# A linear-attention kernel: v and the turned sums in one PSUM bank, the state in one bank per half, head blocks exchanged, and a reordered prologue

### Which function is being tuned?

```python
h = noisy_gated_patches(x)                 # 16 x 64 image tokens of 128, from 256 pixels each
h = concatenate([h, txt], axis=1)          # 576 tokens in each of 16 sequences
a = layernorm(h)
q = (elu(a @ Wq + bq) + 1) / sqrt(E)       # 8 heads of E = 16
k = elu(a @ Wk + bk) + 1
v = a @ Wv + bv
lam = 0.9 + 0.1 * sigmoid(a @ Wd + bd)     # one decay for each head and token
cum = clip(cumsum(log(lam)), -50, 50)
qd, kd = q * exp(cum), k * exp(-cum)
num = qd @ cumsum(outer(kd, v))            # causal, with a running state
den = qd @ cumsum(kd) + 1e-6
o = (num / den) @ Wo + bo
h = h + o * rsqrt(mean(o * o) + 1e-8) * norm_scale
h = h + ffn(layernorm(h))                  # leaves its input unchanged where no opcode is marked
```

### What was edited?

The turned sums `oT`, the output projection `o`, and v with the cumulated decays now lie in one PSUM bank (`bankV`), and the bank `bankT` is gone; `bankST` has one bank for each half. ScalarE copies v to SBUF (`vs`), from which VectorE makes `vp`. `make_v`, `turn`, `project` and `cumulate` wait for different events, as the diff shows. The addition to the state is one block of four products instead of two blocks of two. For the second half (the second sequence) the two blocks of four heads are written to exchanged partitions, so its products with the state and its turn use the other two quarters of the array. The turn is done in two parts, with the masked products of the second tile between them. In the prologue the column sums and row products come first, the noisy weights are made one layer at a time, the third gate product precedes the second inner product, the third Mish and the table load come before the loop, the first group's q blocks of tile 0 are made by a masked product on VectorE (a new constant `own`), and the rows are loaded earlier.

```diff
@@ -157,14 +157,14 @@
...
-        st_ps = bankST[:, 0:2 * SB].rearrange("p (b n) -> p b n", b=2)
-        oT_ps = bankT[:, 0:GT]
-        o_ps = bankT[:, 0:GT].rearrange("p (t n) -> p t n", t=TILES)
-        sum_ps = bankST[:, 0:QKVD]
-        row_ps = {n: bankN[:, 0, a:a + w] for n, (a, w) in ROW.items()}
-        gate_ps = [bankT, bankS[:, 0, :], bankN[:, 0, :]]
-        inner_ps = [bankX, bankS[:, 1, :], bankN[:, 1, :]]
-        himg_ps = [bankV, bankST, bankT]
+        st_ps = bankST[:, :, 0:SB]
+        oT_ps = bankV[:, 0:GT]
+        o_ps = bankV[:, 0:GT].rearrange("p (t n) -> p t n", t=TILES)
+        sum_ps = bankST[:, 0, 0:QKVD]
+        row_ps = {n: bankST[:, 1, a:a + w] for n, (a, w) in ROW.items()}
+        gate_ps = [bankS[:, 0, :], bankN[:, 0, :], bankS[:, 0, :]]
+        inner_ps = [bankS[:, 1, :], bankN[:, 1, :], bankS[:, 1, :]]
+        himg_ps = [bankV, bankST[:, 0, :], bankV]
...
@@ -221,11 +222,11 @@
 
             sp.dma_start(cols[:], cols_in).then_inc(cols_sem, 16)
             sp.dma_start(eo[:], eo_in[0:1, :].broadcast_to([P, 2 * D])).then_inc(cols_sem, 16)
+            sp.dma_start(rows[:], rows_in).then_inc(rows_sem, 16)
             sp.dma_start(w12[:], noisy_w).then_inc(n_sem, 16)
             sp.dma_start(sw12[:], noisy_sw).then_inc(n_sem, 16)
             load_pixels(0)
             sp.dma_start(wts[:], wts_in).then_inc(wts_sem, 16)
-            sp.dma_start(rows[:], rows_in).then_inc(rows_sem, 16)
             sp.dma_start(cst[:], cst_in).then_inc(cst_sem, 16)
 
             def load_text(g):
@@ -264,9 +265,10 @@
                         sp.wait_ge(s_sc, TILES * (n - 2))
                     else:
                         sp.wait_ge(s_zero, 1)
+                    x0 = P if n == 0 else 0
                     for h4 in range(HB):
-                        sp.dma_start(qbd[n % GROUPS][h4::HB, h4, :],
-                                     q[n % GROUPS][h4::HB, :]).then_inc(s_qbd[n % GROUPS], 16)
+                        sp.dma_start(qbd[n % GROUPS][h4::HB, h4, x0:],
+                                     q[n % GROUPS][h4::HB, x0:]).then_inc(s_qbd[n % GROUPS], 16)
                 if 0 <= m - 1:
                     store(m - 1)
                 if 0 <= c and c + 3 < N_GROUPS:
@@ -303,20 +305,20 @@
                                    start=True, stop=True)
                 mm.then_inc(s_hps, 1)
 
+            pe.wait_ge(s_const, 1)
+            pe.wait_ge(rows_sem, 16)
+            pe.matmul(bankST[:, 1, 0:3 * D], all_ones[0:2, :], rows[:, 0:3 * D], start=True, stop=True).then_inc(s_rows, 1)
+            pe.matmul(sum_ps, all_ones[0:2, :], rows[:, 3 * D:], start=True, stop=False)
+            pe.wait_ge(wts_sem, 16)
+            pe.matmul(sum_ps, minus_ones[:, :], wts[:, 0:QKVD], start=False, stop=True).then_inc(s_colsum, 1)
             pe.wait_ge(s_noise, 1)
             image_gate(0)
+            pe.wait_ge(s_noise, 2)
             image_inner(0)
-            pe.wait_ge(s_const, 1)
-            pe.wait_ge(wts_sem, 16)
-            pe.matmul(sum_ps, minus_ones[:, :], wts[:, 0:QKVD], start=True, stop=False)
-            pe.wait_ge(rows_sem, 16)
-            pe.matmul(sum_ps, all_ones[0:2, :], rows[:, 3 * D:], start=False, stop=True).then_inc(s_colsum, 1)
-            pe.matmul(bankN[:, 0, 0:3 * D], all_ones[0:2, :], rows[:, 0:3 * D], start=True, stop=True).then_inc(s_rows, 1)
             image_h(0)
             image_gate(1)
+            image_gate(2)
             image_inner(1)
-            pe.wait_ge(s_parts, 2)
-            image_gate(2)
             pe.wait_ge(cst_sem, 16)
 
             def scores(g, j):
@@ -324,8 +326,11 @@
                 r = g % GROUPS
                 if T == 0:
                     pe.wait_ge(s_small, 1)
+                    pe.wait_ge(s_qfirst, 1)
+                    pe.wait_ge(s_u, 3)
                 if j == 0:
                     pe.wait_ge(s_k, g + 1)
+                if T == 1 or (j == 0 and T > 0):
                     pe.wait_ge(s_qbd[r], 16 * HB * (g // GROUPS + 1))
                 if T > 0:
                     pe.wait_ge(s_A, T)
@@ -343,18 +348,21 @@
...
+            def rows_of(half, hh):
+
+                x = hh if half == 0 else 1 - hh
+                return slice(C * x, C * x + C)
+
...
-                        mm = pe.matmul(den[C * hh:C * hh + C, :, :, E], eps_i[tok, tok],
+                        mm = pe.matmul(den[rows_of(half, hh), :, :, E], eps_i[tok, tok],
...
@@ -371,8 +379,8 @@
...
-                        mm = pe.matmul(nd_ps[ch, half, SB * j:SB * j + SB], q[r][ch, x0:x0 + C], S[j][ch, half, :],
-                                       start=False, stop=False, skip_group_check=True)
+                        mm = pe.matmul(nd_ps[rows_of(half, hh), half, SB * j:SB * j + SB], q[r][ch, x0:x0 + C],
+                                       S[j][ch, half, :], start=False, stop=False, skip_group_check=True)
...
@@ -387,51 +395,53 @@
...
-                            mm = pe.matmul(nd_ps[C * hh:C * hh + C, half, c0:c0 + W1E], A[j][tok, hh, h4, :],
+                            mm = pe.matmul(nd_ps[rows_of(half, hh), half, c0:c0 + W1E], A[j][tok, hh, h4, :],
                                            vp[r][tok, j, HB * hh + h4, :], start=False, stop=(h4 == HB - 1),
...
-            def add_state(g, j, half):
+            def add_state(g, j):
                 T = TILES * g + j
                 r = g % GROUPS
                 if T % CHUNKS == CHUNKS - 1:
                     return
+                if j == 0:
+                    pe.wait_ge(s_kt, g + 1)
+                if T > 0:
+                    pe.wait_ge(s_S, state_copies(T))
+                else:
+                    pe.wait_ge(s_himg, 2)
+                for half in (0, 1):
+                    tok = slice(C * half, C * half + C)
+                    for hh in (0, 1):
+                        mm = pe.matmul(st_ps[C * hh:C * hh + C, half, :], ktok[r][tok, j, C * hh:C * hh + C],
+                                       vp[r][tok, j, HB * hh:HB * hh + HB, :], start=(T % CHUNKS == 0),
+                                       stop=True, skip_group_check=True)
+                mm.then_inc(s_st, 1)
+
+            def turn(g, half):
                 if half == 0:
-                    if j == 0:
-                        pe.wait_ge(s_kt, g + 1)
-                    if T > 0:
-                        pe.wait_ge(s_S, state_copies(T))
-                    else:
-                        pe.wait_ge(s_himg, 2)
+                    pe.wait_ge(s_on, 2 * g + 2)
+                    if g > 0:
+                        pe.wait_ge(s_t, g)
+                    if g + 2 < N_GROUPS:
+                        pe.wait_ge(s_vc, g + 3)
                 else:
-                    pe.wait_ge(s_first, state_copies(T) + 1)
-                tok = slice(C * half, C * half + C)
-                for hh in (0, 1):
-                    mm = pe.matmul(st_ps[C * hh:C * hh + C, half, :], ktok[r][tok, j, C * hh:C * hh + C],
-                                   vp[r][tok, j, HB * hh:HB * hh + HB, :], start=(T % CHUNKS == 0 and half == 0),
-                                   stop=True, skip_group_check=True)
-                mm.then_inc(s_st if half else s_first, 1)
-
-            def turn(g):
-                pe.wait_ge(s_on, 2 * g + 2)
-                if g > 0:
-                    pe.wait_ge(s_t, g)
-                else:
-                    pe.wait_ge(s_himg, 3)
+                    pe.wait_ge(s_turned, g + 1)
                 for j in range(TILES):
-                    for half in (0, 1):
-                        for hh in (0, 1):
-                            ch = slice(C * hh, C * hh + C)
-                            x0 = P * j + C * half
-                            mm = pe.matmul(oT_ps[ch, x0:x0 + C], on[g % GROUPS][ch, half, j, :],
-                                           cst_of["ident"][ch, ch], start=True, stop=True, skip_group_check=True)
-                mm.then_inc(s_oTps, 1)
+                    for hh in (0, 1):
+                        x0 = P * j + C * half
+                        rw = rows_of(half, hh)
+                        mm = pe.matmul(oT_ps[C * hh:C * hh + C, x0:x0 + C], on[g % GROUPS][rw, half, j, :],
+                                       cst_of["ident"][rw, rw], start=True, stop=True, skip_group_check=True)
+                mm.then_inc(s_oTps if half else s_turned, 1)
 
             def project(g):
                 if g == 0:
                     pe.wait_ge(s_bias, 1)
                 pe.wait_ge(s_oT, g + 1)
+                if g + 2 < N_GROUPS:
+                    pe.wait_ge(s_clip, g + 3)
...
@@ -449,7 +459,11 @@
...
             def make_v(g):
                 if g > 0:
-                    pe.wait_ge(s_vp, g)
+                    pe.wait_ge(s_clip, g)
+                if g == 2:
+                    pe.wait_ge(s_himg, 3)
+                if g > 2:
+                    pe.wait_ge(s_t, g - 2)
...
@@ -468,6 +482,10 @@
             def cumulate(g):
                 r = g % GROUPS
```

(87 more changed lines are left out.)

### Where does the old version spend its time?

One profiled execution on the slowest core, in us unless ns is written; L12 is line 12 of the kernel. 1 busy time (PEld: TensorE's weight loads), 2 busy tenths in 40 slices (PEclk: granted clock), 3 DMA queues, 4 the chain that ended last, 5 costly groups with the idle time before them and its releaser, 6 DMA issues.

```text
span 297.0 us, 13635 instructions
## 1 busy us (share of the span) xinstructions
PE 263.5 (89%) x5750; PEld 207.6 (70%) x5750; DVE 186.2 (63%) x839; ACT 145.1 (49%) x419; POOL 168.6 (57%) x326
## 2 busy tenths in 40 slices
PE   0788899999999999999999999999999999999630
PEld 0443678877877887877788787778877787787520
DVE  2263374767766766776767678676767767766331
ACT  3115335555556555555646555554565555555210
POOL 6030331577557657755765766577567657753563
PEclk9999799999999999999999999999999999999955
DMA  5700010121121122122212221221231122101111
GB/s 184 193 0 7 23 55 22 39 83 50 44 75 55 52 62 83 40 62 69 67 47 55 83 58 41 68 70 37 63 84 55 51 64 82 43 24 49 30 29 26
DMA packets 26305, 17.26 MB, mean 58 GB/s; under 512 B 3458, under 2 KB 25602, under 8 KB 26244
## 3 DMA queue, kind: packets, MB, share of 16 engines
q1 hardware_dynamic: 26244, 16.38, 19.4%
HBM read 6.47 MB, written 4.72 MB: 38 GB/s over the span
## 4 chain that ended last, share of the span: by engine, by line
PE 53%; DVE 24%; ACT 11%; POOL 6%; issue 3%; DMA 1%; POOLq 0%; SPq 0%; ACTq 0%; DVEq 0%
ACT sq L594 7%; PE bankS L336 6%; PE bankN L390 5%; PE bankT L427 5%; PE bankST L411 5%; PE bankX L462 5%; PE bankX L466 4%; PE bankT L438 4%; PE bankN L374 4%; PE bankV L454 4%; DVE stat L653 4%; DVE on L755 3%; POOL h L811 3%; DVE tt L762 3%; POOL rr L809 3%
## 5 line engine op out<-in xcount | busy, mean ns | idle before, releaser
L559 ACT ACTIVATE A<-bankS 128x512 f32<-128x512 f32 x72 | 43.0, 598 | 52.2 <-PE bankS L341 52.2
L390 PEld LDWEIGHTS bankN<-vp,A 64*64 64x64 f32 x2304 | 50.0, 134 | 3.0 <-issue 1.2
L390 PE MATMUL bankN<-vp,A 64*64 64x17 f32 x2304 | 52.0, 205 | 0.0
L336 PE MATMUL bankS<-qbd,k 64*64 64x256 f32 x576 | 51.9, 396 | 0.0
L411 PE MATMUL bankST<-vp,ktok 64*64 64x68 f32 x512 | 42.9, 234 | 0.0
L799 POOL TENSOR_TENSOR rn<-ve,minus_half 128x3 f32<-128x3 f32 x24 | 21.0, 876 | 37.3 <-DVE ve L661 37.3
L786 POOL TENSOR_TENSOR rn<-ve,minus_half 128x3 f32<-128x3 f32 x24 | 20.7, 862 | 34.0 <-DVE ve L661 34.0
L811 POOL TENSOR_TENSOR h<-h,tt 128x384 f32<-128x384 f32 x24 | 24.1, 1005 | 23.5 <-DVE tt L762 23.5
L653 DVE BATCH_NORM_STATS2 stat<-h 128x6 f32<-128x128 f32 x144 | 31.2, 272 | 6.3 <-POOL h L811 6.3
L411 PEld LDWEIGHTS bankST<-vp,ktok 64*64 64x64 f32 x512 | 30.6, 133 | 6.0 <-issue 2.7
L804 POOL TENSOR_SCALAR xn<-h,rn 128x128 f32<-128x128 f32 x72 | 31.8, 455 | 2.5
(11 more groups left out here) (120 smaller groups left out, 533.4 us busy)
## 6 DMA issues: line engine op xcount, KB each, us to landing
qbd<-q SPq DMA_DIRECT2D x96, 48.0 KB, 1.9
result<-y SPq DMA_DIRECT2D x48, 96.0 KB, 2.4
h<-in_txt SPq DMA_DIRECT2D x32, 96.0 KB, 2.6
h<-in_txt SPq DMA_DIRECT2D x16, 64.0 KB, 2.6
pix<-in_patches SPq DMA_DIRECT2D x1, 512.0 KB, 6.1
h<-himg SPq DMA_DIRECT2D x7, 64.0 KB, 1.9
pix<-in_patches SPq DMA_DIRECT2D x1, 384.0 KB, 4.8
wts<-in_weights SPq DMA_DIRECT2D x1, 324.0 KB, 4.5
```

The lines of the kernel that those rows point to most:

```text
L336: pe.matmul(sc_ps[C * half:C * half + C, hh, :], k[r][ch, x0:x0 + C], qbd[r][ch, :, x0:x0 + C], start=True, stop=False, skip_group_check=True)
L390: mm = pe.matmul(nd_ps[C * hh:C * hh + C, half, c0:c0 + W1E], A[j][tok, hh, h4, :], vp[r][tok, j, HB * hh + h4, :], start=False, stop=(h4 ...
L559: act.activation(A[j][:, :, :, :].rearrange("p b h l -> p b (h l)"), sc_ps, ACT.Relu).then_inc(s_A, 1)
```

### How long did it take before?

| | |
|---|---|
| time, median of 3 (lowest to highest) | 298.48 us (298.4 to 298.83) |
| the profiled execution's own time | 298.77 us |
| its span | 297.0 us |
| PE busy | 263.5 us, 89% of the span |
| PEld busy | 207.6 us, 70% |
| DVE busy | 186.2 us, 63% |
| ACT busy | 145.1 us, 49% |
| POOL busy | 168.6 us, 57% |
| chain that ended last | PE 53%, DVE 24%, ACT 11%, POOL 6% |
| PE busy from 0 to 10 us, from 10 to 25 us | 0.46 us, 13.56 us |
| PE busy from 100 to 200 us | 97.86 us |

### What did the forecast say?

TensorE was taken as the steady limit, a group's length set by how early its output projection starts. 298.5 us less 8.5 us in the groups and 5.5 us in the prologue gave 284.5 us, range 277 to 294 us.

### Did it help?

Slower: a run takes 1.3% more time than it did.

| | before | after |
|---|---|---|
| time, median of 20 | 298.37 us (294.46 to 300.39) | 301.52 us (299.57 to 302.94) |
| ratio to before, 95% interval | | 1.0132 (1.0103 to 1.0161) |
| profiled execution: its own time, span | 298.77 us, 297.0 us | 300.14 us, 298.4 us |

A forecast was written before the change was run, and what follows sets the result against it.

The forecast's parts named there:

- The wait for the clip: In each group, the output projection now waits for the clip, since v and turned sums share a bank: 0.4 to 0.5 us lost.
- TensorE's saving ahead of the k product: In each group, whole state additions, four-quadrant q times state products and the split turn save TensorE 0.9 us.
- the estimate of 0.25 us for an addition with its products: Before the scores, a whole state addition with its q times state products takes 0.25 us; a half addition's stretch took 0.41 us.
- The net per group: TensorE's saving less the added waits: each group 0.35 us shorter, 8.5 us over 24 groups.
- The copy of v: In each group, ScalarE's copy of v holds the turn for perhaps 0.1 us.
- The prologue's sum: Before the groups, two savings of 4.5 and 2 us less a cost of 1 us: 5.5 us gained.
- the column sums and row products: In the prologue, moved ahead of the weights, they no longer stand between first inner product and first u: 4.5 us saved.
- a table load and a Mish: In the prologue, the 1.28 us table load leaves the path of the first q, with a Mish: 2 us saved.
- a product on VectorE: In the prologue, making the first q blocks by a VectorE product costs 1 us.
- The rival: Quadrants don't run together, the turn gains nothing; clip wait costs 10 us, prologue returns 5.5: 303 us; slower 0.09.

### Why was the prediction wrong?

The forecast was 284.5 us, from 298.5 less 8.5 us in the groups and 5.5 us in the prologue; the kernel took 301.52 us, against 298.37 before.

**The main cause.** The output projection now waits in TensorE's order for the clip of the cumulated decays, because both use the bank of v. A group is counted here from one opening of its sums on TensorE to the next; in between come the q product, the k product and the projection. The clip stands behind `k` in VectorE's order, and `k` behind its exponential on ScalarE, so from the k product to the projection a group takes a fixed 2.36 us instead of 1.60 in the mean. That is 0.76 us in 22 groups, about 17 us. With nothing but this wait added, the kernel before took 314.74 us, 17.6 us more than its 297.14 us in the same set of runs; with nothing but the clip moved ahead of `k`, the changed kernel took 290.8 us. The first shows the size of the loss, the second that the order on VectorE makes most of it: with the clip moved, 1.78 us are left.

**The wait for the clip was named, but put at 0.45 us per group: the term was mis-sized, and measured 0.76 us.** Two things were missing. The estimate compared the clip's end with the start of the projection in a single group, and in the kernel before the distance from the k product to the projection is 1.78, 1.57 or 1.46 us by the group's position in its pair; the group that was read had the longest, so the smallest loss. Its clip ends 0.44 us after the projection's start, those of the two other positions 0.64 and 0.75 us. And the clip's end was taken for the projection's start, while the trace of the changed kernel shows another 0.15 us between them. The mean of the three, 0.61 us, and 0.15 us are the 0.76 us: the trace of before had all of it but the 0.15.

**TensorE's saving ahead of the k product was put at 0.9 us per group; it is 0.34 us** (0.14 before the q product, 0.20 from there to the k product). This is the larger of the two errors: 0.56 us in 24 groups are 13 us, where the waits, 0.76 instead of 0.55 us, are 5. The mechanism was right: in the trace of the kernel before most of the eight passes of q with the state start in pairs about 60 ns apart, after the change they start in fours, 59 ns apart in a group's second tile and 110 ns right behind the opening, which is four quadrants at a time. In the Trainium skill, the page TensorEngine Tiling (Array Packing), section Key Properties, says that tiles of the array work independently, in parallel; these starts agree. But the estimate of 0.25 us for an addition with its products failed. In the first tile of a group they take 0.41 us up to the scores, in the second 0.29 us, and both are what the half addition with its products took before: the quadrants made room for the second half's addition and no more. What was gained lies behind that: 0.22 us from the first tile's scores to the q product, 0.17 of it in the masked products, among which the second half's addition no longer stands, though the groups that begin a pair are no shorter from opening to q product (1.40 us before, 1.41 after); and 0.20 us from the second tile's scores to the k product, 0.15 of it in the masked products and the turn. With the exchange and the split turn alone the kernel before took 292.51 us, 1.5% less than its 297.14 us on the same chip. A group of it takes 10.08 us, less than the 10.22 us of the changed kernel with the clip moved: even then the shared bank costs 0.19 us between the k product and the projection, and the state addition in one block saves 0.09 us ahead of them.

**Some of what was saved had no place on the path.** From the projection to the next opening a group takes 3.20 us against 3.21, though one addition left this stretch. In two of the three positions it is set by the chain of square, mean square and division: the wait at its end, for the division, was 0.20 us before and is 0.30 us now, 15 times in either trace. In the last group of a pair (3.08 and 3.06 us) no addition stood there.

**The net per group was forecast at -0.35 us and is +0.40 us.** The forecast was a difference of two estimates of like size, 0.9 and 0.55 us; one was more than twice too large and the other too small, which turned the sign. The copy of v, thought to hold the turn for 0.1 us, is not seen: the turn follows the last products of the scores at once.

**The prologue's sum came out, but only its larger term is shown.** The forecast was 4.5 us for the column sums and row products, 2 us for a table load and a Mish that leave the path, less 1 us for a product on VectorE: 5.5 us. With the old prologue put back the changed kernel took 306.62 us, about 5 us more, and without this gain the change would have been 3% slower. The first `u`, the VectorE result that the image tokens' product waits for, starts 4.3 us earlier in the profiled execution of the changed kernel, and 3.9 us earlier in that of the kernel with the clip moved, which has the same prologue: the first term was right. But the table load still stands in the chain of both traces (1.28 us, from 16.77 and from 19.67 us). From the first u to the first opening the kernel before took 18.27 us, the changed kernel 16.15 us, and the one with the clip moved 18.69 us. So the net gain of 1 us that was forecast for this part is absent from one trace. The 2.1 us in the other come with a TensorE that reached its 2.4 GHz level at 11.37 instead of 18.23 us: two gate products alone are 2.1 us shorter there than with the clip moved. What made the level rise earlier is open. Another part of the 5 us lies behind the first opening, in a stretch at a granted clock of 0.5 from 32.20 to 39.03 us that the trace with the old prologue has and the changed kernel's has not; its first group takes 11.68 instead of 9.84 us. Nothing of this clock was in the forecast, so that the sum fits is in part luck.

**The rival was close.** The forecast's way to slower was that the wait for the clip outweighs what the quadrants give; it named 303 us. It was right on the wait, and wrong in the condition: the quadrants do run together, and it happened all the same.

### What carries over to other kernels?

A new wait between engines is priced as the chain behind it, from the last point that the waiting engine sets itself: here k product, exponential, `k`, clip, projection, 2.36 us by the rows. Every step is counted that stands ahead of the awaited one in its engine's order, whether it feeds it or not; if one does not, as `k` does not feed the clip, move it behind. Work that leaves the stretch ahead of such a chain shortens the path, work inside the chain's shadow gives nothing; and where groups differ by position, read one of each kind before a difference is multiplied by their number.

### What did the runs show of the hardware that was not expected?

A product of 64 by 64 with 17 columns comes no faster than one with 68: in the masked products of a group's first tile in the changed kernel each quadrant starts a pass every 58 to 59 ns, and in the second tile's products of q with the state every 59 ns. So products as narrow as these gained from more quadrants at a time, and 17 columns brought nothing over 68.

The same prologue ran at two speeds. The second gate product (384 columns, four passes) took 1.29 us in the profiled execution of the changed kernel, and 2.56 us in that of the kernel with the clip moved ahead of `k`, whose prologue is the same and whose first opening came at 30.99 instead of 28.00 us. The windows of the two stretches, the changed kernel first (busy us of PE, PEld, DVE, ACT and POOL, then the granted clock, DMA share and GB/s):

```profile
12.75:14.05 1.30, 1.29 (x5) 0.41 (x4) 1.20 (x7) 0.00 (x0) 0.00 (x0) 1.00 0.17 32
```

```profile
13.50:16.06 2.56, 2.56 (x6) 1.35 (x5) 2.39 (x12) 0.00 (x0) 0.73 (x1) 1.00 0.05 13
```

The view gives the granted clock as 1.00 in both, but in the second stretch that stands for no record at all. The first clock record in the trace of the changed kernel starts at 11.37 us, in that of the run with the clip moved at 18.23 us, both at 1.00, the 2.4 GHz level. The passes change at the same moments: those of 384 columns start every 0.64 us in the second stretch and every 0.32 us in the first, a factor of two as between 1.2 and 2.4 GHz, and in the run with the clip moved the passes of 512 columns go from 0.85 to 0.43 us with the one that starts at 18.33 us. So a 1.00 ahead of the first clock record is no reading, and the spacing of equal passes tells the level. In the four traces with the old prologue the first record starts at 20.64 to 21.96 us, and a stretch at 0.5 follows that begins between 30.88 and 32.20 us, 3.41 us long in three and 6.83 us in the one with the old prologue put back; the two traces with the new prologue have none before 274 us. Ahead of the fall, from 28 to 32 us, TensorE was busy for 2.26 us in the kernel before. In the 4 us ahead of the rise it was busy for 2.83 us in the changed kernel, and for all 4 in the run with the clip moved. What made the clock rise 7 us earlier in one of two executions of the same prologue was not found. The 3 us are likely part of why the run with the clip moved stayed above the middle of its expectation; that was not tried.
